# A mixture-of-experts block: where the second layer's weights are waited for, and when the first tiles' tokens are turned

**Trace summary.** The page is one execution under the profiler, slowest core; times in us unless marked ns, Lnnn a source line. Parts: engine busy times, 40 slices in busy tenths (PEclk is TensorE's granted clock), DMA queues, the critical chain, the costliest instruction groups (busy, mean ns, idle before and its releaser), DMA issues.

```text
span 464.1 us, 9339 instructions
## 1 busy us (share of the span) xinstructions
PE 422.6 (91%) x2917; PEld 280.8 (61%) x2917; DVE 303.1 (65%) x681; ACT 225.0 (48%) x774; POOL 176.4 (38%) x200
## 2 busy tenths in 40 slices
PE   2688998999989987989699999999999999999997
PEld 2455666666756753434355665556555488888885
DVE  3489989988999745990355555545555887856513
ACT  2869998899799813200144344434443633112211
POOL 3655767576757610002322332233300277730000
PEclk9989999999999999999799999999999999999999
DMA  6413475332221105928415544455442377840202
GB/s 187 142 58 87 151 244 162 94 110 73 69 75 40 48 24 203 448 97 363 157 59 169 184 159 145 154 181 171 146 118 92 115 234 243 284 122 0 90 0 90
DMA packets 27549, 64.84 MB, mean 140 GB/s; under 512 B 5104, under 2 KB 7152, under 8 KB 27248
## 3 DMA queue, kind: packets, MB, share of 16 engines
q1 hardware_dynamic: 21744, 45.40, 27.9%
q0 software_dynamic: 5760, 18.88, 13.5%
HBM read 45.39 MB, written 18.87 MB: 138 GB/s over the span
## 4 chain that ended last, share of the span: by engine, by line
PE 72%; DVE 13%; ACT 8%; issue 4%; DMA 1%; POOL 0%; DVEq 0%; ACTq 0%
PE bank L645 19%; PE bank L607 15%; PE bank L404 9%; PE bank L621 7%; ACT experts L704 6%; PE bank L445 5%; PE bank L462 3%; PE bank L513 3%; PE bank L497 2%; PE bank L450 2%; DVE experts L861 2%; PE bank L504 2%; DVE experts L874 1%; DVE oT_parts L879 1%; PE bank L596 1%
## 5 line engine op out<-in xcount | busy, mean ns | idle before, releaser
L704 ACT ACTIVATE experts<-bank,experts 128x128 f32<-128x128 f32 x256 | 91.7, 415 | 3.2 <-DVE experts L861 3.2
L383 POOL DMA_INDIRECT gathered<-xn_dram,slot_token x40 | 38.6, 964 | 127.5 <-PE bank L404 89.3
L345 POOL TENSOR_TENSOR experts<-experts 128x512 f32<-128x512 f32 x64 | 66.3, 1046 | 39.4 <-DVE experts L868 39.4
L404 PE MATMUL bank<-ident,experts 128*128 128x128 f32 x384 | 60.9, 291 | 19.1 <-DVE experts L856 9.6
L607 PE MATMUL bank<-experts,shared 128*64 x320 | 75.0, 388 | 0.0
L610 PE MATMUL bank<-xnT,shared 128*64 128x256 f32 x320 | 74.9, 388 | 0.0
L404 PEld LDWEIGHTS bank<-ident,experts 128*128 128x128 f32 x384 | 45.5, 147 | 40.4 <-DVE experts L856 12.9
L704 ACT ACTIVATION_READ_ACCUMULATOR experts<-bank,experts 128x1 f32 x256 | 65.5, 256 | 0.0
L645 PE MATMUL bank<-x_parts,ws_parts 128*128 128x512 f32 x264 | 61.7, 391 | 0.0
L607 PEld LDWEIGHTS bank<-experts,shared 128*64 128x64 f32 x320 | 42.9, 139 | 24.7 <-issue 4.7
L645 PEld LDWEIGHTS bank<-x_parts,ws_parts 128*128 128x128 f32 x264 | 49.6, 188 | 10.7 <-issue 0.5
(11 more groups left out here) (138 smaller groups left out, 727.0 us busy)
## 6 DMA issues: line engine op xcount, KB each, us to landing
y_dram<-shared SPq DMA_DIRECT2D x40, 256.0 KB, 2.3
xs<-x SPq DMA_DIRECT2D x16, 256.0 KB, 3.2
experts<-keys_t SPq DMA_DIRECT2D x64, 64.0 KB, 1.9
xn_dram<-experts SPq DMA_DIRECT2D x16, 256.0 KB, 3.3
experts<-w_t SPq DMA_DIRECT2D x1, 4096.0 KB, 14.0
out<-xs SPq DMA_DIRECT2D x16, 256.0 KB, 2.9
ws_down<-wc_t SPq DMA_DIRECT2D x1, 1024.0 KB, 7.4
experts<-ctx SPq DMA_DIRECT2D x4, 256.0 KB, 3.8
```

What stands on the lines that cost most here:

```text
L345: pool.tensor_tensor(p4, p4, s4, ALU.mult).then_inc(normed[j], 1)
L383: pool.indirect_dma_start(gathered[:, t % RING, :], None, xn_dram, bass.IndirectOffsetOnAxis(ap=slot_token[:, t:t + 1].bitcast(U32), axis= ...
L404: last = pe.transpose(dst[:, c * P:(c + 1) * P], src[:, c * P:(c + 1) * P], ident[:, :])
L704: last = nc.scalar.activation(probs[:, h * P:(h + 1) * P], bank[j][:, g * P:(g + 1) * P], ACT.Exp, bias=neg_max[:, h:h + 1], accum_out=row ...
```

**Timings so far.**

| | before |
|---|---|
| time, median of 3 runs | 465.33 us (463.8 to 466.73) |
| profiled execution, its own time | 466.16 us |
| its span in the trace | 464.1 us |
| mean granted TensorE clock | 0.989 |
| TensorE busy | 422.6 us (91%) |
| VectorE busy | 303.1 us (65%) |
| ScalarE busy | 225.0 us (48%) |
| GpSimd busy | 176.4 us (38%) |
| chain that ended last, by engine | PE 72%, DVE 13%, ACT 8%, issue 4%, DMA 1% |

**Reference program.**

```python
x = x + tanh(g_xattn[0]) * attention(layernorm(x), ctx_512)      # 16 x 128 tokens of 512
x = x + tanh(g_ffn[0]) * ffn(layernorm(x))

def ffn(x):                                     # x: 2048 tokens
    routing = softmax(x @ gate_w.T)             # 16 experts
    topw, sel = top_k(routing, 2)
    topw = topw / sum(topw)
    combine = zeros((T, E)).at[arange(T)[:, None], sel].set(topw)
    hmid = silu(einsum('th,eih->tei', x, w1)) * einsum('th,eih->tei', x, w3)
    moe_out = einsum('tei,ehi->th', hmid * combine[:, :, None], w2)
    shared = silu(x @ ws_gate.T) * (x @ ws_up.T) @ ws_down.T
    return moe_out + sigmoid(x @ shared_gate_w.T) * shared
```

**Modification.** TensorE does three quarters of the shared down product, turns the tokens of tiles 0 and 1, and then does the last quarter. It waits for the first layer's weights behind that, and for the second layer's just ahead of the first second layer. ScalarE waits for the end of the shared down product ahead of the tiles, and for the second layer's weights just ahead of its first copy of them. VectorE copies the first-layer weights of tiles 0 and 1 ahead of adding the shared product to the result, not behind it.

```diff
@@ TensorE
             pe.wait_ge(tokens_done, 1)
-            for ic in range(IC):
+            for ic in range(IC - 1):
                 shared_down(0, ic)
-            pe.wait_ge(w13_loaded, 16)
-            pe.wait_ge(w2_loaded, 16)
...
-            for p in range(GROUPS + 2):
+            pe.wait_ge(silu_s_done, IC)
+            for t in group(0):
+                turn_tokens(t)
+            shared_down(0, IC - 1)
+            pe.wait_ge(w13_loaded, 16)
+
+            for p in range(1, GROUPS + 2):
                 for t in group(p):
                     turn_tokens(t)
...
                     first_layer(t)
                 if p == GROUPS + 1:
                     shared_gate(1, 0)
+                if p == 2:
+                    pe.wait_ge(w2_loaded, 16)
                 for t in group(p - 2):
                     second_layer(t)
@@ ScalarE
-            act.wait_ge(experts_done, 1)
-            act.wait_ge(w2_loaded, 16)
+            act.wait_ge(down_s_done, IC)
...
                         save_tokens(later)
+                if p == 1:
+                    act.wait_ge(w2_loaded, 16)
                 for t in group(p - 1):
                     copy_w2(t)
@@ VectorE
+            w13_of = w13.rearrange("p (e c) n -> p e c n", e=E)
+
+            def copy_w13(t):
+                expert = dve.value_load(part_expert[0:1, t * PARTS + 1:t * PARTS + 2], min_val=0, max_val=E - 1)
+                need(dve, up_done, t - 1)
+                nc.vector.tensor_copy(w13_second[t % 2], w13_of[:, bass.ds(expert, 1), :, :].rearrange(
+                    "p a c n -> p (a c) n")).then_inc(second_w13, 1)
+
+            dve.wait_ge(w13_loaded, 16)
+            for t in (0, 1):
+                copy_w13(t)
             add_shared(0)
...
-            w13_of = w13.rearrange("p (e c) n -> p e c n", e=E)
-
-            def copy_w13(t):
-                expert = dve.value_load(part_expert[0:1, t * PARTS + 1:t * PARTS + 2], min_val=0, max_val=E - 1)
-                need(dve, up_done, t - 1)
-                nc.vector.tensor_copy(w13_second[t % 2], w13_of[:, bass.ds(expert, 1), :, :].rearrange(
-                    "p a c n -> p (a c) n")).then_inc(second_w13, 1)
-
-            dve.wait_ge(w13_loaded, 16)
-            for t in (0, 1):
-                copy_w13(t)
             for p in range(GROUPS + 2):
```

**Predicted.** TensorE and two transfers were taken to bound the stretch in turn. At full clock 0.8 us is gained; with 2.6 us of half clock the first layer comes 1.8 us later. Forecast 466.8 us, range 463.0 to 469.3.

**After the run.** New time over old: 1.0061, so slower.

| | before | after |
|---|---|---|
| time, median of 16 runs each | 465.54 us (463.8 to 466.96) | 468.48 us (466.44 to 469.87) |
| ratio, with its 95% interval | | 1.0061 (1.0045 to 1.0078) |
| profiled execution, its own time | 466.16 us | 469.04 us |
| its span | 464.1 us | 467.3 us |
| shared down product starts | 208.08 us | 209.22 us |

The account below looks back on a forecast made before the run.

Parts of the forecast that it names:

- Tile 0 is there, tile 1 is not: Turns asked for at 218.6: tile 0's gather has landed, tile 1's lands at 223.4, so TensorE waits about 219.3 to 223.4.
- The gathers are late because of the load: Ahead of the first layer: tile 1's gather, issued at 209.82 beside the big load, took 13.6 us.
- Half clock: Turn 1 and much of the last product quarter run at half clock after 4.1 us standing still: about 2.6 us lost.
- The sum: Up to the first layer: 229.9 at full clock, 232.4 with half clock, 1.8 us later than 230.7, kept to the end.
- The way to the other side: Tile 1 lands before 219, clock holds, first layer at about 226.0: 460.6 us; faster by over 1% had chance 0.08.

**Why the prediction was right, and where a term was off.**

**Main cause of the outcome.** The kernel became 2.9 us slower (465.54 to 468.48 us, ratio 1.0061, 1.0045 to 1.0078) because TensorE now stands still for 4.6 us in the middle of the shared down product, for the gather of tile 1, and does the last quarter only afterwards, in good part at half clock. With tile 1's turn alone put behind the product the kernel took 461.4 us, 7 us less than the changed kernel and 3.7 us less than the kernel before, timed beside it (465.2). With both turns behind the product it took 463.3 us. The rest of the change is thus a gain; the place of one turn of 0.6 us turns it into a loss.

**Tile 0 is there, tile 1 is not.** The prediction held that the gather of tile 0 lands before its earlier turn is asked for and that of tile 1 about 4 us after (9.4 and 13.6 us in the trace before, beside a load of 14.0 us). In the changed kernel they took 9.5 and 13.8 us; tile 0's turn waited for nothing, tile 1's for 4.60 us (forecast 4.1). This step held, and it is the one that gives the sign: the idle time before the first turns looked like a wait for the weights, but a gather that landed in the same microsecond stood behind it. These rows of the chain of the kernel after show the gather on the path, with the turn (L404) and the quarter (L513) behind it:

```profile
210.95 13.83 DMA gathered<-xn_dram,slot_token
...
224.82 1.11 PE bank L404 x4
225.94 5.31 PE bank L513 x8
```

**The gathers are late because of the load.** The prediction assumed this. With the load of the second layer's weights cut from 4.2 MB to the 0.26 MB of one expert, the changed kernel's three first gathers landed in 3.9 to 4.4 us, both turns ran back to back, and the kernel took 460.6 us. The Trainium skill, page "DMA: Bandwidth & Descriptors", section "Queues, rings and completion order", says that each transfer engine takes turns between the queues that it has work for, a packet at a time. By that rule a gather beside a big load on another queue gets only part of each engine; the traces agree in this, with 13.8 us beside the load and at most 4.4 us beside the small one. The turn-taking itself no run here shows.

**Half clock.** The prediction expected the granted clock to fall in the wait and priced that at 2.6 us. The granted clock fell from 1.00 to 0.50 within 222.0 to 223.3, after TensorE had stood still since 220.2, and rose within 229 to 230. With the wait partly filled by 24 turns of other data the clock stayed at 1.00, tile 1's turn and the quarter took 4.4 us together instead of 6.4, and the kernel took 466.4 us: half clock cost 2.0 us by the traces and 2.1 by the times, less than the 2.6 forecast. The Trainium skill, page "TensorE: Matmul & The Clock Gate", section "What's actually happening", has the engine at 1.2 GHz when idle and at 2.4 GHz when busy; the granted clock of 0.50 and 1.00 agrees, and so does the length of one 128x512 step of the quarter, at most 1.06 us at half clock against 0.59.

**The sum.** The prediction had the first layer start 24.3 us after the product's start (at 232.4, the product at 208.1), and it started 24.46 us after it. That this came so near is partly luck, as three terms were off and cancel: tile 1's turn began 0.3 us later than forecast, half clock cost 2.0 us and not 2.6, and the two saves and two turns ahead of the first layer took 2.45 us and not 2.1. Forecast was the first layer effectively 1.8 us later than before, with half clock counted in. In the two traces the first layers of tiles 0 and 1 ended after 26.16 us before (234.24 - 208.08) and 28.15 us after (237.37 - 209.22), counted from the product's start: 2.0 us later. These are the last rows of the first layers in the chains that ended last, the kernel before and the kernel after (start, length, what):

```profile
234.21 0.03 PE bank L610
```

```profile
237.34 0.03 PE bank L607
```

From there both traces ran 229.9 us to the end of their spans (464.1 and 467.3): the difference was kept, as forecast.

**The term that was too small.** Forecast was 1.5 us slower, 0.3 less than the sum's 1.8, for which the prediction gives no reason; measured was 2.9 us (2.1 to 3.6 by the interval). The two profiled executions differ by the same 2.9 us (466.16 and 469.04), their spans by 3.2. Of these, 2.0 us arise in the stretch that the change rearranges, and 1.14 us lie ahead of it: the product begins at 209.22 and not at 208.08, with nothing changed up to there. This second part is not shown to come from the change, as the four kernels of the experiments, with the same code up to the product, began it between 207.6 and 208.8. It is a part that the prediction put at nothing.

What makes up the remaining 0.9 us (2.9 - 2.0) between the medians stays open. One candidate is the 1.6 us of half clock on the first layers with which the prediction charged the kernel before in every execution: of 19 timed runs of that kernel three had a mean granted clock of 1.000 and took 463.8 to 464.0 us, while none of the 16 runs of the changed kernel had 1.000 (0.985 to 0.996). Against it stands that both profiled executions, which have the half clock, lay equally far above the medians of their kernels, by 0.6 us (466.16 against 465.54, 469.04 against 468.48).

**The way to the other side.** The prediction priced turns without a wait at 460.6 us. Where the load was cut away 460.6 us were measured; that the two agree to the tenth is chance, as the first layer there started 17.3 us after the product's start and the price stood on 17.9. With the full load the same comes almost within reach by order alone: 461.4 us.

**What to carry to other kernels.**

When work is moved ahead of a wait, look up the landing time of everything that it needs, transfer by transfer, as it is beside the traffic of that stretch: a median over the kernel (here 3.8 us for these gathers) hides the ones that count (13.6 us). Transfers that land together hide one another (here a load and a gather, within 0.1 us), and taking away the wait for one only shows the next. Put work that may have to wait behind work that needs nothing: here a quarter of the product, for which everything was there, stood 4.6 us behind a turn's wait and then ran 5.5 us at half clock for the most part, instead of 3.7.

**What the runs showed of the hardware.**

- A gather of 128 rows of 2 KB took 9.4 to 9.6 us when it was issued about 1 us ahead of a load of 4.2 MB, 13.6 to 13.9 us when issued about 0.5 us behind it, 12.5 to 12.8 us when issued about 2 us behind it, and 3.9 to 4.4 us with the load cut to 0.26 MB.
- Standstills of TensorE differ in what they do to its clock. After 4.6 us of it the clock was at 0.50; with the same time filled with 2.78 us of turns and then 1.85 us idle it stayed at 1.00. Before the change it fell too, within 225 to 226 us, after idle pieces of 1.26 and 0.26 us; with both turns behind the product it stayed at 1.00 in the trace, through idle pieces of 1.00, 0.16 and 1.08 us. The window of the kernel before in which it fell:

```profile
225.00:226.00 1.00, 0.76 (x4) 0.42 (x4) 1.00 (x2) 0.52 (x1) 0.70 (x2) 0.70 0.00 0
```

- With both turns behind the product ten runs lay between 461.6 and 466.7 us, the slowest with the lowest mean granted clock (0.989; 0.996 in the fastest). Their spread of 5.1 us is larger than the effect of the change itself (2.9 us), so a single run, or a single trace, can't decide between two of these schedules.
